# Column halves around each turn of the keys in a sort of graph edges

## What was changed

The multiply ahead of the first turn of a merge is issued as two multiplies of 1024 columns, and the last exchange ahead of the second turn as four operations of 512 columns instead of two of 1024. `to_turn` is counted up for each half, so TensorE may start on the left eight transposes when the left half is there. VectorE's copy counts on a semaphore of its own. The first exchange behind a merge's first turn goes by halves too, in merges 2 to 7: the left half waits for VectorE's copy alone, the right half for ScalarE's. Behind the second turn, and in merge 1 behind the first, both copies are waited for as before.

```diff
+                def exchange_after_turn(half):
+                    dve.wait_ge(copied, state["turns"])
+                    exchange_in(SIDES[0], half)
+                    dve.wait_ge(half_out, state["turns"])
+                    exchange_in(SIDES[1], half)
+                    state["at"] = 1 - state["at"]
+
+                def exchange_before_turn(half):
+                    dve.wait_ge(exchanged, state["done"])
+                    for side in SIDES:
+                        exchange_in(side, half)
+                    for n in (2, 0):
+                        dve.wait_ge(exchanged, state["done"] - n)
+                        dve.sem_inc(to_turn, 1)
+                    state["at"] = 1 - state["at"]
+
                 def turn_keys():
-                    dve.sem_inc(to_turn, 1)
                     state["turns"] += 1
                     dve.wait_ge(half_turned, 2 * state["turns"] - 1)
                     to = keys[1 - state["at"]]
-                    nc.vector.tensor_copy(to[:, 0:SL // 2], turned[:, 0:SL // 2]).then_inc(half_out, 1)
-                    dve.wait_ge(half_out, 2 * state["turns"])
+                    nc.vector.tensor_copy(to[:, SIDES[0]], turned[:, SIDES[0]]).then_inc(copied, 1)
...
-                    link(nc.vector.tensor_scalar(keys[1 - state["at"]][:], keys[state["at"]][:], change[:, n:n + 1], None, ALU.mult))
+                    for side in SIDES:
+                        nc.vector.tensor_scalar(keys[1 - state["at"]][:, side], keys[state["at"]][:, side], change[:, n:n + 1], None,
+                                                ALU.mult).then_inc(to_turn, 1)
                     state["at"] = 1 - state["at"]
                     turn_keys()
+                    if n == 1:
+                        dve.wait_ge(copied, state["turns"])
+                        dve.wait_ge(half_out, state["turns"])
                     for m in range(n - 1, -1, -1):
-                        exchange(1 << m)
-                    dve.wait_ge(exchanged, state["done"])
+                        if m == n - 1 and m:
+                            exchange_after_turn(1 << m)
+                        elif m:
+                            exchange(1 << m)
+                        else:
+                            exchange_before_turn(1)
                     turn_keys()
+                    dve.wait_ge(copied, state["turns"])
+                    dve.wait_ge(half_out, state["turns"])
...
-                    pe.wait_ge(to_turn, n + 1)
                     for c in range(CHUNKS):
+                        if c % (CHUNKS // 2) == 0:
+                            pe.wait_ge(to_turn, 2 * n + 1 + c // (CHUNKS // 2))
```

More of the change, by code:

```diff
@@ L368, in sort_edges @@
         half_turned = st.sem("so_half_turned")
+        copied = st.sem("so_copied")
         half_out = st.sem("so_half_out")
@@ L408, in _, with exchange_in @@
                 state = {"at": 0, "done": 0, "turns": 0}
-                def exchange(half, mirrored=False):
-                    if state["done"]:
-                        dve.wait_ge(exchanged, state["done"])
-                    of, to = (k[:].rearrange("p (n two h) -> p n two h", two=2, h=half)
+                def exchange_in(columns, half, mirrored=False):
+                    of, to = (k[:, columns].rearrange("p (n two h) -> p n two h", two=2, h=half)
                               for k in (keys[state["at"]], keys[1 - state["at"]]))
@@ L420, in exchange @@
                     state["done"] += 2
+                def exchange(half, mirrored=False):
+                    if state["done"]:
+                        dve.wait_ge(exchanged, state["done"])
+                    exchange_in(slice(0, SL), half, mirrored)
+                    state["at"] = 1 - state["at"]
+                SIDES = (slice(0, SL // 2), slice(SL // 2, SL))
+                def exchange_after_turn(half):
[5 more added lines that the diff above has]
+                def exchange_before_turn(half):
+                    dve.wait_ge(exchanged, state["done"])
+                    for side in SIDES:
[3 more added lines that the diff above has]
+                        dve.sem_inc(to_turn, 1)
                     state["at"] = 1 - state["at"]
                 def turn_keys():
-                    dve.sem_inc(to_turn, 1)
                     state["turns"] += 1
```

## The program it belongs to

```python
edge_index = jnp.stack([src, dst])
x = x + _L0_gnn_ref(_layernorm(x, axis=-1), src, dst, ...)      # segment_max, segment_sum over row
x = x + _L0_ffn_ref(_layernorm(x, axis=-1)[None], ...)[0]
x = x + _L1_gnn_ref(_layernorm(x, axis=-1), batch0, edge_index, 64, ...)
x = x + _L1_ffn_ref(_layernorm(x, axis=-1)[None], ...)[0]
```

## The kernel as it stood

| What | us |
| --- | --- |
| Median of three runs | 5583.39 (5578.36 to 5587.77) |
| The profiled execution, its time | 5573.82 |
| Its span | 5571.7 |
| VectorE busy, whole span | 3876.5 (70%) |
| TensorE matmul busy | 3672.6 (66%) |
| min of an exchange, 171 of them | 209.5, 1225 ns each |
| max of an exchange, 171 of them | 208.2, 1218 ns each |

### One profiled run, no edit

One profiled execution on the slowest core, in us unless ns is written; L12 is line 12 of the kernel. 1 busy time (PEld: TensorE's weight loads), 2 busy tenths in 40 slices (PEclk: granted clock), 3 DMA queues, 4 the chain that ended last, 5 costly groups with the idle time before them and its releaser, 6 DMA issues. The chain is left out here.

```text
span 5571.7 us, 68116 instructions
## 1 busy us (share of the span) xinstructions
PE 3672.6 (66%) x15970; PEld 2711.9 (49%) x15971; DVE 3876.5 (70%) x5862; ACT 2006.2 (36%) x7777; POOL 2634.9 (47%) x2633
## 2 busy tenths in 40 slices
PE   4455057366666666666666656277995655897998
PEld 2233056244444444444444444166995655334887
DVE  6988689588888888888888866586334799603111
ACT  1111000355555555555555534152552100231332
POOL 0000348777777777777777755522663300001332
PEclk9777555688888888888888866588997577898999
DMA  3000301688888888888888897453224100500111
GB/s 105 34 35 35 115 26 45 221 241 241 241 241 240 241 241 241 241 241 241 241 242 240 238 176 175 147 163 98 71 70 141 52 0 0 161 0 29 48 51 32
DMA packets 366121, 785.96 MB, mean 141 GB/s; under 512 B 66083, under 2 KB 211537, under 8 KB 365518
## 3 DMA queue, kind: packets, MB, share of 16 engines
q0 software_dynamic: 187264, 597.05, 38.9%
q1 hardware_dynamic: 178774, 187.93, 9.9%
HBM read 639.63 MB, written 146.06 MB: 141 GB/s over the span
## 5 line engine op out<-in xcount | busy, mean ns | idle before, releaser
L1040 POOL DMA_INDIRECT at_kv<-kv_table,at_index x1920 | 1814.4, 945 | 672.6 <-issue 545.6
L1073 PE MATMUL at_sums<-at_weighted,ident 128*128 128x264 f32 x3840 | 1337.8, 507 | 877.8 <-DVE at_weighted L1181 877.8
L1073 PEld LDWEIGHTS at_sums<-at_weighted,ident 128*128 128x128 f32 x3840 | 891.9, 243 | 1293.4 <-DVE at_weighted L1181 1081.5
L1125 ACT ACTIVATE at_state<-at_state,at_fade 128x33 f32<-128x33 f32 x3840 | 870.6, 310 | 141.7 <-DVE at_state L1191 141.7
L1162 DVE TENSOR_TENSOR at_product<-at_kv,at_query 128x1024 f32<-128x1024 f32 x480 | 585.8, 1220 | 306.2 <-DMA at_kv<-kv_table,at_index 302.0
L1169 DVE TENSOR_REDUCE at_score<-at_product 128x32 f32<-128x1056 f32 x480 | 601.4, 1253 | 49.4
L1181 DVE TENSOR_TENSOR at_weighted<-at_kv,at_power 128x1056 f32<-128x1056 f32 x480 | 598.1, 1246 | 0.1
L1064 PE MATMUL at_query<-q_all,ident 128*128 x960 | 360.6, 465 | 88.8 <-PEq L893 76.8
L1116 ACT ACTIVATE at_power<-at_gap 128x32 f32<-128x32 f32 x480 | 96.5, 201 | 871.6 <-DVE at_gap L1175 871.6
L1751 POOL IOTA routed_slots_node<- 128x50 f32 x1 | 0.2, 173 | 666.3 <-ACTq L1748 666.3
L1064 PEld LDWEIGHTS at_query<-q_all,ident 128*128 128x128 f32 x960 | 240.7, 251 | 152.0 <-issue 89.7
(11 more groups left out here) (580 smaller groups left out, 6211.8 us busy)
## 6 DMA issues: line engine op xcount, KB each, us to landing
part_states<-at_state SPq DMA_DIRECT2D x480, 136.0 KB, 3.5
at_kv<-kv_table,at_index POOLq DMA_INDIRECT x1920, 4.0
kv_table<-qkv_kv SPq DMA_DIRECT2D x50, 260.0 KB, 2.1
xn<-mixture_y SPq DMA_DIRECT2D x12, 896.0 KB, 8.9
mixture_w<-in_L_ffn_W SPq DMA_DIRECT2D x16, 512.0 KB, 8.7
routed_wd<-in_L_ffn_Wd SPq DMA_DIRECT2D x8, 1024.0 KB, 11.8
extra_states<-at_empty SPq DMA_DIRECT2D x1, 6800.0 KB, 36.7
jr_more<-extra_states SPq DMA_DIRECT2D x7, 952.0 KB, 6.7
```

The lines of the kernel that those rows point to most:

```text
L1040: nc.gpsimd.indirect_dma_start(kv[:, u, j, :], None, kv_dram, bass.IndirectOffsetOnAxis(ap=index[:, u, j:j + 1], axis=0)).then_inc(gathere ...
L1073: last = nc.tensor.matmul(to, ident[:], weighted[:, u % RING, j, :], start=(j == 0), stop=(j == QUAD - 1))
L1125: last = nc.scalar.activation(state[:, u % SLOTS, at], state[:, (u - 1) % SLOTS, at], ACT.Copy, scale=fade[:, u % RING, h:h + 1])
```

## Timing with the edit

The edit hardly moved the run time (-0.35%).

The changed kernel takes 5562.81 us in the median of seven runs (5561.66 to 5565.87), the kernel before 5583.12 us (seven runs, 5578.36 to 5587.77). The ratio is 0.9965, with a 95% interval of 0.9953 to 0.9976: 20.3 us faster, and 13 to 26 us by the interval. The sort is 19.1 us shorter between them; the stages behind it up to the end of attention, from the first store of the edges to the load of `jr_main`, took 2963.4 us in the trace of before and 2972.6 us in that of the changed kernel. The four other traces of this document have 2960.2 to 2964.5 us there, and what lengthened it in this one is not shown. So the sort is read by itself, and the whole change by the medians.

What follows compares the result with a forecast made beforehand. The prediction took one serial chain, VectorE, TensorE, a copy, VectorE again, to bound the sort around the turns. Savings of 9.9 + 0.5 + 7.5 = 17.9 us, all on the path, led to 5565 us, range 5556 to 5576.

Steps and rivals of the forecast that it cites:

- First turns: Multiply to second exchange: earlier TensorE and left exchange during ScalarE's copy save 1.65 us in merges 2-7, 0.5 in merge 1.
- the early start: TensorE starts on a ready left half: 0.54 us earlier in a first turn, 1.07 us in a second.
- Second turns: Exchange ahead of the second turn: left half ready at 1.3 us, TensorE starts at 1.4, not 2.47; 7.5 us for seven.
- More operations cost little here: Split exchange ahead of second turns: the fixed cost of two more operations is hidden in the wait.
- All of it on the path: End of sort: edge stores wait for projected rows hanging on the last turn, so both tails move earlier and 17.9 us counts.
- the later stages shift whole with the barrier: Stages behind the sort start behind a barrier, so they move earlier by the sort's whole gain.
- The prediction's other side: End of sort: projected rows held by their own stores, gain ends in a wait; with drift, time about 5590 us.

Runs made afterwards that it cites:

- the four experiments: Against the kernel before (5572.58 us): first turns alone split, 5562.72; second turns alone, 5564.33; change with first turn's exchange whole, 5561.30; change with two projection steps moved ahead, 5551.33.

## Looking back

### Why the prediction was right, and which terms were off

**The main cause.** The change takes VectorE's idle time out of the turns of the keys. In a first turn TensorE starts when half of the sign multiply is done, and VectorE exchanges the left columns while ScalarE still copies the right ones: from the multiply to the second exchange 6.77 to 6.90 us instead of 8.49 to 8.56, in six merges. In a second turn TensorE starts when half of the exchange is done: with only these turns split, 6.23 us instead of 7.23 at the same granted clock (0.50), in seven merges. With the first turns split alone the stretch from the first multiply to the edge store was 9.7 us shorter, with the second turns alone 5.7 us, with both 19.1 us, and the kernel went from 5583.12 to 5562.81 us.

**First turns: 10.4 us forecast, 10.5 measured.** The prediction put the early start at 0.54 us and the whole at 1.65 us a merge. The traces have 0.54 in merge 1 and 1.67 on average in the others (1.59 to 1.78). With the exchange behind the turn put back whole, the turn took 8.03 us, which gives the shares: 0.5 us for the early start, 1.14 us for the left exchange in the wait.

**Second turns: 7.5 us forecast, 8.3 measured.** The mechanism was right, the size was off in two ways. The forecast took 1.07 us from each turn; at a granted clock of 0.50 it is 1.00, since the exchange behind the turn now starts 0.09 us after ScalarE's copy instead of 0.04, behind two waits instead of one. The forecast also took the transposes to last as long as in the trace of before. In the changed kernel part of them ran at a granted clock of 1.00, in merge 1 above all (0.79 on average, 5.55 us for the turn). With the second turns split alone, all at 0.50, they took 6.23 us each. The early start by itself was worth 6.8 us (50.5 to 43.6) and not 7.5, and the other 1.5 us are the clock: the transposes of the second turns took 24.25 us in all in the changed kernel and 25.74 there. The forecast did not have this term, and that its sum came so close owes something to luck.

**More operations cost little here.** The forecast priced an exchange operation of 512 elements at 0.69 us, and 0.61 when another follows. The trace shows 0.69 us, and starts 0.61 apart (312.17 and 312.78). The page "VectorE: DVE Perf Modes" of the Trainium skill, in its section on the fixed extra latency per instruction, gives (N + 151) / 0.96 ns for a float32 tensor_tensor add of N elements, 691 ns at N = 512. The trace agrees for min and max, with 0.68 to 0.69 us. In the second turn the cost of the cut lies within a wait: the right half is done at 319.88, and TensorE, at 230 ns a transpose from 318.79, wants it at about 320.6. In the first turn part of it is paid: the right half takes 1.33 us (313.66 to 314.99) where half of a whole exchange takes 1.20, which the forecast had counted.

**All of it on the path: right.** The prediction said that the edge stores wait for projected rows that hang on the last turn, so that both ends move together. From the end of the last transposes to the store it was 33.7 us before (531.65 to 565.34) and 33.5 us after (513.08 to 546.60). With two projection steps and their stores taken out of that tail, the stretch fell by 3.1 us more, to 312.23, and the store followed VectorE's last operation by 0.07 us. The prediction's other side was that the projected rows are held by their own stores and not by the last turn. Then the tail would have grown as the turn came earlier; it did not, and TensorE has no idle time between its last transposes and the end of its last step.

That the later stages shift whole with the barrier is borne out by the medians: in the four experiments the time fell by 9.9, 8.3, 11.3 and 21.3 us where the stretch fell by 9.7, 5.7, 12.3 and 22.2 us. In the changed kernel the median fell by 20.3 us and the stretch by 19.1, and this difference is within the spread. The 5565 us forecast were 2 us above the measured 5562.81, of which 1.2 us are the turns and the tail (19.1 us and not 17.9).

### What to carry to other kernels

Where engines hand a tile around in turn, cut the piece at the edge of each handover and let the next engine start on the half that is ready; a wait for another engine's copy is a place for work on the half that is already there. Only the operations next to the handover need cutting, since elsewhere the fixed cost of an instruction would be paid with no wait to hide it (a whole exchange takes VectorE 2.37 us from start to end, one cut in halves 2.50). Before counting on such a gain, follow every chain that the barrier behind waits for: here a side job, not the sort, released the store, and the gain was whole only because that job hung on the same turns. Once the sort is shorter, look at that side job again: with two of its steps done earlier the stretch was 3.1 us shorter still.

### What the runs showed of the hardware

Between two traces of kernels with the same transposes, the granted clock at a given turn can differ, and with it the time: 0.79 and 5.55 us for the second turn of merge 1 in the changed kernel, 0.50 and 6.24 us with the second turns alone, although TensorE had idled 2.5 us ahead of the turn in both. In the first 2 us of the projection steps behind the last turn it was 1.00 in the changed kernel and 0.54 with the second turns alone, and from the end of the last transposes to the edge store it took 33.5 and 34.5 us. The page "TensorE: Matmul & The Clock Gate" of the Trainium skill says in its Part 1, on the clock gate, that the throttled state is the default and that activity releases it. The trace agrees: in the changed kernel the transposes of merge 5, behind 11.0 us of idle, had 0.50, and the projection steps behind the last turn, on which TensorE works without a pause, had 1.00. What tipped it earlier in one trace than in the other stays open, and so does whether it is the kernel or the single execution, as each kernel has one trace. So gains of parts that were run alone need not add up in their traces: 15.4 us of 19.1 here.

A second semaphore wait right ahead of a VectorE operation cost 0.05 to 0.08 us, also when the first was met long before. With one wait the exchange started 0.03 to 0.05 us behind ScalarE's copy, in the kernel before and in the changed kernel's first turns; with two, one right behind the other, it was 0.09 to 0.12 us in the changed kernel and in all four experiments (8.63 us against 8.55 for a whole first turn with the exchange uncut, 7.29 against 7.23 for a whole second).
